# Edge aggregation of a graph network: gathers ahead of their stage, VectorE work by four tiles

### Which function is being tuned?

```python
xW = (x @ W).reshape(n, heads, out_ch)
e = leaky_relu(sum(xW * a_src)[src] + sum(xW * a_dst)[dst], 0.2)
w = exp(e - segment_max(e, dst)[dst])
z = segment_sum(w, dst)
out = segment_sum(xW[src] * (w / z[dst]), dst) + bias
```

### Which lines change?

- Slots come in units of four tiles, cut from new buffers and from buffers that others own: the network's state `xT` and its normed copy `xn`, 3.2 MB each. `park` copies both to DRAM during `table_rows`, `back` copies them back during `aggregate`. All `slots` gathers are issued in the weight stage, in each of the five attention layers: 32, 96, 76, 116 and 92, where it was 0, 48, 24, 40 and 28.
- A `lent` unit is used once: later gathers go round the other slots alone. So gather g, from `slots` on, waits until tile g - (slots - lent) is summed. Lent are 48 slots in the second, fourth and fifth attention layer, none in the others.
- One-hots, the scaling of heads on VectorE, the copy of weights beside the rows, and the loads of block numbers are done for four tiles at once. In the first attention layer VectorE scales two heads, not one, and ScalarE two, not three, and three pairs of PSUM banks are used, not two.
- The weights now stand beside the rows in every layer, so that the separate narrow matmul of the weights falls away.
- `fill` is written in `table_rows`, behind each tile's scores, and read by ScalarE's queue into one buffer that serves as L and B.

```diff
 EB = 1
-HOT, TB = 12, 4
+HB, TB = 3, 4
...
+        L = s.sb("L", [TT, CT, 128, H])
         d0 = s.sb("d0", [TT, CT, H])
-        Z, B = [s.sb(x, [TT, CT, H, 128]) for x in ("Z", "B")]
-        L = s.sb("L", [TT, CT, H, 128]) if spare is None else spare[0:TT, 0:CT, :].unsqueeze(2)
+        Z = s.sb("Z", [TT, CT, H, 128])
+        B = L[:, :, :, :].rearrange("p c q h -> p c h q")
...
-                for t in range(T):
-                    pool.indirect_dma_start(fill[:, :], bass.IndirectOffsetOnAxis(ap=G.first_at[:, t:t + 1], axis=0),
-                                            AL[:, t, H:2 * H], None).then_inc(dmoved, 16)
-                pool.wait_ge(dmoved, 16 * T)
                 for g in range(CT):
                     pool.indirect_dma_start(d0[:, g, :], None, fill[:, :],
                                             bass.IndirectOffsetOnAxis(ap=G.tile_first[:, g:g + 1], axis=0)).then_inc(dgot, 16)
-                for g in range(CT):
-                    at = g * TT * 128
-                    pool.dma_start(dT[:, g, :, :], fill[at:at + TT * 128, :].rearrange("(t q) h -> t q h", t=TT)).then_inc(dload, 16)
-                if sums:
-                    for g in range(sums.slots):
-                        sums.gather(pool, g)
+                for g in range(sums.slots):
+                    sums.gather(pool, g)
...
             def _(act):
+                for g in range(CT):
+                    at = g * TT * 128
+                    act.dma_start(L[:, g, :, :], fill[at:at + TT * 128, :].rearrange("(t q) h -> t q h", t=TT)).then_inc(dload, 16)
...
                     for h in range(H):
-                        ins = v.tensor_tensor_scan(L[:, g, h, :], G.keep[:, g, :], dT[:, g, :, h], d0[:, g, h:h + 1], ALU.mult, ALU.add)
...
                     c(ins)
                 if loops:
-                    c(v.tensor_tensor(flat(Z), flat(Z), flat(B), ALU.subtract))
+                    c(v.tensor_tensor(Z[:, :, :, :], Z[:, :, :, :], B, ALU.subtract))
                     for g in range(CT):
                         ins = v.tensor_tensor(B[:, g, :, :], B[:, g, :, :], G.ends_run[:, g, :].unsqueeze(1).to_broadcast([TT, H, 128]),
                                               ALU.mult)
                     ins.then_inc(tail, 1)
                 else:
-                    v.tensor_tensor(flat(Z), flat(Z), flat(B), ALU.subtract).then_inc(tail, 1)
+                    v.tensor_tensor(Z[:, :, :, :], Z[:, :, :, :], B, ALU.subtract).then_inc(tail, 1)
 
 
 class EdgeSums:
 
 
-    def __init__(self, G, s, table, W, H, TW, acc, slots, room=None):
-        self.G, self.table, self.W, self.H, self.TW, self.acc, self.slots = G, table, W, H, TW, acc, slots
+    def __init__(self, G, s, table, W, H, TW, acc, slots, rooms=(), lent=()):
+        self.G, self.table, self.W, self.H, self.TW, self.acc = G, table, W, H, TW, acc
         self.HT = TW.shape[2] if H else 0
         self.WH = W + self.HT
         self.wide = self.WH > 512
-        self.banks = 2 if self.wide else 5
+        self.banks = 3 if self.wide else 5
         self.C = W // H if H else W
-        self.split = 0 if H == 1 else 1 if self.wide else H // 2
-        width = self.WH if self.wide else W
-        if room is None:
-            self.R = s.sb("R", [128, slots, width])
-        else:
-            self.R = room[:, 0:slots * width].rearrange("p (u w) -> p u w", u=slots)
-        self.hot = [s.sb(f"hot{j}", [128, P]) for j in range(HOT)]
-        self.got = [s.sem(f"got{j}") for j in range(slots)]
+        self.split = 0 if H <= 1 else H // 2
+        four = TB * self.WH
+        self.units = [room[:, i * four:(i + 1) * four].rearrange("p (u w) -> p u w", u=TB)
+                      for room in list(lent) + list(rooms) for i in range(room.shape[1] // four)]
+        self.lent = TB * sum(room.shape[1] // four for room in lent)
+        for i in range(slots // TB):
+            self.units.append(s.sb(f"R{i}", [128, TB, self.WH]))
+        self.slots = TB * len(self.units)
+        self.hot = [s.sb(f"hot{j}", [128, TB, P]) for j in range(HB)]
+        self.got = [s.sem(f"got{j}") for j in range(self.slots)]
         self.summed, self.put, self.hot_done, self.tails, self.low, self.high = [s.sem("edge_" + x) for x in (
             "summed", "put", "hot", "tails", "low", "high")]
 
+    def at(self, g):
+        ring = self.slots - self.lent
+        return (g, 0) if g < self.slots else (self.lent + (g - self.slots) % ring, 1 + (g - self.slots) // ring)
+
+    def row(self, g):
+        u = self.at(g)[0]
+        return self.units[u // TB][:, u % TB, :]
+
+    def free(self, eng, g):
+        if g >= self.slots:
+            eng.wait_ge(self.summed, g - (self.slots - self.lent) + 1)
+
     def gather(self, pool, g):
-        u = g % self.slots
-        if g >= self.slots:
-            pool.wait_ge(self.summed, g - self.slots + 1)
-        pool.indirect_dma_start(self.R[:, u, 0:self.W], None, self.table[:, :],
-                                bass.IndirectOffsetOnAxis(ap=self.G.edges[:, g, 0:1], axis=0)).then_inc(self.got[u], 16)
+        self.free(pool, g)
+        pool.indirect_dma_start(self.row(g)[:, 0:self.W], None, self.table[:, :],
+                                bass.IndirectOffsetOnAxis(ap=self.G.edges[:, g, 0:1], axis=0)).then_inc(self.got[self.at(g)[0]], 16)
 
     def landed(self, eng, g):
-        eng.wait_ge(self.got[g % self.slots], 16 * (g // self.slots + 1))
+        u, turn = self.at(g)
+        eng.wait_ge(self.got[u], 16 * (turn + 1))
 
     def scalar(self, act, g):
         if not self.H:
             return
-        u, W, C = g % self.slots, self.W, self.C
-        if self.wide and g % TB == 0:
-            if g >= self.slots:
-                act.wait_ge(self.summed, g + TB - self.slots)
-            act.activation(self.R[:, u:u + TB, W:self.WH], self.TW[:, g:g + TB, :], ACT.Copy).then_inc(self.tails, 1)
+        r, C = self.row(g), self.C
         self.landed(act, g)
         for h in range(self.split, self.H):
-            ins = act.activation(self.R[:, u, h * C:(h + 1) * C], self.R[:, u, h * C:(h + 1) * C], ACT.Copy, scale=self.TW[:, g, h:h + 1])
+            ins = act.activation(r[:, h * C:(h + 1) * C], r[:, h * C:(h + 1) * C], ACT.Copy, scale=self.TW[:, g, h:h + 1])
         ins.then_inc(self.high, 1)
 
-    def one_hot(self, v, g):
-        if g >= HOT:
-            v.wait_ge(self.summed, g - HOT + 1)
-        v.tensor_tensor(self.hot[g % HOT][:, :], self.G.iota[:, :], self.G.edges[:, g, 2:3].bitcast(F32).to_broadcast([128, P]),
+    def one_hots(self, v, b):
+        if b >= HB:
+            v.wait_ge(self.summed, (b - HB + 1) * TB)
+        v.tensor_tensor(self.hot[b % HB][:, :, :], self.G.iota[:, :].unsqueeze(1).to_broadcast([128, TB, P]),
+                        self.G.edges[:, b * TB:(b + 1) * TB, 2:3].bitcast(F32).to_broadcast([128, TB, P]),
                         ALU.is_equal).then_inc(self.hot_done, 1)
 
-    def scale(self, v, g):
-        if self.split:
-            self.landed(v, g)
-            r = self.R[:, g % self.slots, 0:self.split * self.C].rearrange("p (h c) -> p h c", h=self.split)
-            v.tensor_tensor(r, r, self.TW[:, g, 0:self.split].unsqueeze(2).to_broadcast([128, self.split, self.C]), ALU.mult).then_inc(self.low, 1)
-
-    def add(self, v, g):
-        b = v.value_load(self.G.bucket[0:1, ts(g, 1)], min_val=0, max_val=T - 1)
+    def scale(self, v, b):
+        if not self.H:
+            return
+        g, n = b * TB, self.split
+        four = self.units[self.at(g)[0] // TB]
+        self.free(v, g + TB - 1)
+        v.tensor_copy(four[:, :, self.W:self.WH], self.TW[:, g:g + TB, :]).then_inc(self.tails, 1)
+        if n:
+            for j in range(TB):
+                self.landed(v, g + j)
+            r = four[:, :, 0:n * self.C].rearrange("p t (h c) -> p t h c", h=n)
+            v.tensor_tensor(r, r, self.TW[:, g:g + TB, 0:n].unsqueeze(3).to_broadcast([128, TB, n, self.C]), ALU.mult).then_inc(self.low, 1)
+
+    def targets(self, nc, b):
+        _, blocks_of = nc.values_load_multi_w_load_instructions(
+            self.G.bucket[0:1, ts(b, TB)], engines=[mybir.EngineType.DVE], min_val=0, max_val=T - 1,
+            skip_runtime_bounds_check_because="a count of at most T - 1 comparisons that hold")
+        return blocks_of
+
+    def add(self, v, g, b):
         k = g % self.banks
         v.wait_ge(self.summed, g + 1)
         if g:
@@ -2490,26 +2507,23 @@
             v.tensor_tensor(to, to, self.G.PS[0:P, k, 0:self.WH], ALU.add).then_inc(self.put, 1)
 
     def tensor(self, pe, g):
-        u, k, half = g % self.slots, g % self.banks, self.WH // 2
-        pe.wait_ge(self.hot_done, g + 1)
+        r, k, half, b = self.row(g), g % self.banks, self.WH // 2, g // TB
+        hot = self.hot[b % HB][:, g % TB, :]
+        pe.wait_ge(self.hot_done, b + 1)
         if self.H:
-            if self.wide:
-                pe.wait_ge(self.tails, g // TB + 1)
+            pe.wait_ge(self.tails, b + 1)
```

(120 more changed lines are left out.)

### What does the profiler show before the change?

The page is one execution under the profiler, slowest core; times in us unless marked ns, Lnnn a source line. Parts: engine busy times, 40 slices in busy tenths (PEclk is TensorE's granted clock), DMA queues, the critical chain, the costliest instruction groups (busy, mean ns, idle before and its releaser), DMA issues. The chain is left out here.

```text
span 9860.6 us, 111181 instructions
## 1 busy us (share of the span) xinstructions
PE 7015.3 (71%) x31462; PEld 4409.3 (45%) x31462; DVE 5254.3 (53%) x12836; ACT 2744.5 (28%) x6151; POOL 3596.0 (36%) x3597
## 2 busy tenths in 40 slices
PE   6868565997686598499758739947457549847756
PEld 6833333444454465367545426624223235523344
DVE  7841675224888455501277655456389577643221
ACT  0122000222576133122234404312232224422211
POOL 3716574002375376210337637701100127700111
PEclk5589798998898697699879959868789879978878
DMA  4200332102475433044233333400000033310022
GB/s 110 69 6 13 96 105 68 37 30 62 138 204 142 113 104 86 28 140 166 79 112 108 98 102 114 102 3 15 29 1 0 28 112 99 104 26 5 7 67 80
DMA packets 439940, 740.63 MB, mean 75 GB/s; under 512 B 172477, under 2 KB 268699, under 8 KB 437425
## 3 DMA queue, kind: packets, MB, share of 16 engines
q0 software_dynamic: 182080, 437.26, 16.4%
q1 hardware_dynamic: 239123, 276.05, 9.0%
q10 hardware_dynamic: 18136, 20.19, 0.6%
HBM read 659.96 MB, written 72.93 MB: 74 GB/s over the span
## 5 line engine op out<-in xcount | busy, mean ns | idle before, releaser
L2448 POOL DMA_INDIRECT R<-table,edges x1248 | 1208.9, 969 | 617.3 <-issue 245.6
L2490 DVE TENSOR_TENSOR acc<-acc,PS 125x256 f32 (+4 forms) x2080 | 883.9, 425 | 913.2 <-PE PS L2512 694.2
L2448 POOL DMA_INDIRECT room<-table,edges x832 | 801.8, 964 | 464.3 <-PE PS L2512 281.5
L2511 PEld LDWEIGHTS PS<-TW,hot 128*125 128x125 f32 x3328 | 574.2, 199 | 780.7 <-DVE hot L2470 426.2
L2520 PE MATMUL PS<-iota_b,ident_b 128*128 128x500 bf16 x2160 | 851.7, 401 | 6.8 <-PEq L71 6.8
L2464 ACT ACTIVATE R<-R,TW 128x128 f32<-128x128 f32 (+1 forms) x1664 | 611.4, 419 | 416.6 <-DMA R<-table,edges 409.4
L2470 DVE TENSOR_TENSOR hot<-iota,edges 128x125 f32<-128x125 f32 x2496 | 708.5, 285 | 31.4 <-PEq L71 30.5
L2512 PE MATMUL PS<-R,hot 128*125 128x256 f32 x1664 | 604.1, 447 | 154.8 <-issue 73.9
L2511 PE MATMUL PS<-TW,hot 128*125 128x1 f32 (+3 forms) x3328 | 558.5, 238 | 204.8 <-ACT room L2464 75.8
L2268 PE MATMUL PS<-S,hotT 125*128 125x100 bf16 (+1 forms) x6240 | 349.7, 214 | 454.7 <-DVE hotT L2375 443.8
L2464 ACT ACTIVATE room<-room,TW 128x64 f32<-128x64 f32 x1664 | 477.9, 339 | 540.5 <-DMA room<-table,edges 537.3
(11 more groups left out here) (705 smaller groups left out, 13284.2 us busy)
## 6 DMA issues: line engine op xcount, KB each, us to landing
rowb<-slo_row SPq DMA_DIRECT2D x260, 250.0 KB
W<-in_L_ffn_W1p SPq DMA_DIRECT2D x32, 1024.0 KB
W<-in_L_ffn_W2p SPq DMA_DIRECT2D x32, 1024.0 KB
near<-dst_row SPq DMA_DIRECT2D x98, 256.0 KB
R<-table,edges POOLq DMA_INDIRECT x1248, 2.8
W<-in_L_ffn_w SPq DMA_DIRECT2D x16, 1024.0 KB
room<-table,edges POOLq DMA_INDIRECT x832, 2.8
hib<-hi_mask SPq DMA_DIRECT2D x260, 50.0 KB, 5.9
```

The costliest lines, as they stand in the source:

```text
L2448: pool.indirect_dma_start(self.R[:, u, 0:self.W], None, self.table[:, :], bass.IndirectOffsetOnAxis(ap=self.G.edges[:, g, 0:1], axis=0)).t ...
L2490: v.tensor_tensor(to, to, self.G.PS[0:P, k, 0:self.WH], ALU.add).then_inc(self.put, 1)
L2511: pe.matmul(self.G.PS[0:P, k, self.W:self.WH], self.hot[g % HOT][:, :], self.TW[:, g, :], start=True, stop=True)
```

### How fast was the old version?

| | |
|---|---|
| profiled execution, and its span | 9862.32 us, 9860.6 us |
| busy share: TensorE, VectorE, GpSimd, ScalarE | 71%, 53%, 36%, 28% |
| aggregation of the layer with 512 features | 520 us from 2595 us on |
| the other four with weights | 475, 495, 475 and 490 us from 3425, 5150, 5925 and 8145 us on |
| the weight stages ahead of these five | about 200, 172, 185, 163 and 175 us |

### What was expected?

GpSimd's gather issue was taken to set the end of every aggregation. A gain of 230 us less about 135 us given back made about 95 us net, so 9770 us, 8 in 10 between 9695 and 9840.

### Did it help?

New time over old: 1.0048, so close to no change.

The changed kernel takes 9914.4 us (median of 8 runs, 9908.86 to 9920.08), beside 9867.02 us for the one before on the same chip: a ratio of 1.0048, 95% interval [1.0037, 1.0059]. It is slower by 47 us, where 95 us less had been forecast.

The account below looks back on a forecast made before the run.

Parts of the forecast that it names:

- the price of a gather, 1.25 us: All six aggregations: GpSimd issues one gather every 1.25 us, 0.94 us busy and 0.30 us issue.
- off the path: Aggregations: one-hots, scales and register loads by four and the dropped narrow matmul only speed up eating tiles gathered ahead.
- the window of 520 us: Widest aggregation: 416 gathers at 1.25 us make its length of 520 us, with TensorE busy 440 and VectorE 434 us.
- 272 more gathers ahead: Weight stages: 272 more tiles gathered before the aggregations begin, worth 340 us.
- lent slots: Second, fourth, fifth layer: first late gather waits until 49 tiles are summed, losing about 33 us each, 100 in all.
- 10 us in the widest layer: Widest layer's aggregation: it comes near VectorE's pace and loses 10 us more of the gain.
- the sum: Aggregations: gain of 230 us; weight and table stages: about 135 us given back; net gain about 95 us.
- give back 55 us: Weight stages: matmuls slow beside gathers, 361 in 50 us, not 505; one-head stages cost about 40 us, four-head some 15.
- The four-head loops: Four-head weight stages: extra gathers slow their matmuls, costing some 15 us together.
- fills: Table stages: fills of 1.19 us, 25 in a row, now end the stage, costing 5 to 8 us in each of five.
- the copies of `xT` and `xn`: Table stages: parking 6.4 MB ahead of the stores on the same queue costs 10 to 20 us in each of three.
- The rival: Weight and table stages grow 50 us each as copies and 116 gathers crowd row broadcasts: 9900 us; chance of slower 0.06.

### Why was the prediction wrong: the work by four tiles was on the path, through GpSimd?

**The main cause.** GpSimd's gathers set the pace of every aggregation, and the change made the gathers themselves slower. The prediction took the price of a gather, 1.25 us, from the timeline of the kernel before, held it fixed, and called everything that VectorE does by four tiles "off the path". That is the step that failed: the work by four was put at nothing, and it cost some 80 us. A four-tile one-hot is one VectorE operation of 0.67 us with two inputs in SBUF. In the second layer the 79 gathers that start during one last 1.23 us in the mean and up to 1.43 us, instead of 0.95 us. Between the starts of two gathers lay 1.26 to 1.27 us in the mean in the aggregations of rows of 256 before the change, and 1.29 to 1.33 us after it. Over the gathers of the six aggregations (the convolution, then the five layers) that is 13 + 0 + 16 + 22 + 17 + 13 = 81 us (rise of the spacing times the gathers; the widest layer's spacing did not move). Three runs show it from three sides:

- One-hots by four put alone into the kernel before made it 57 us slower (9927.6 us beside 9870.6 us).
- VectorE put back to single tiles in the changed kernel took 49 us off (9865.0 us), level with the kernel before (the widest layer kept its operations by four).
- The same four-tile one-hots, reading the row of numbers from PSUM instead of SBUF, took 78 us off (9836.6 us). That is 0.35% faster than the kernel before, which is the side that was forecast. No gather of the second layer then lasts over 0.96 us.

The last one also says why: not the length of the operation alone, but a second input in SBUF. The Trainium skill, "GPSIMD Engine Reference", 8. Key points, states that GpSimd shares its SBUF interfaces with VectorE and that they contend when a VectorE instruction has two SBUF inputs or runs in a 2-port mode. By that rule, the traces agree: the gather of 1.34 us stands beside a one-hot with two SBUF inputs, the one of 0.95 us beside the same with one. With single tiles of 0.28 us the kernel before hardly paid: its longest gather in the second layer took 1.06 us. The same operations put back into the changed kernel often stand four in a row, and no gather of the second layer took longer than 1.06 us either. In the four-head layers four single scalings follow, and beside them 45 and 5 gathers still lasted over 1.1 us (up to 1.73 us); why they do is open.

The rows of the kernel before held a first sign of it. The prediction read the window of 520 us as the widest aggregation; it holds 404 of the 416 gathers, which is 1.287 us each and not 1.25 us, and the whole aggregation took 549 us. Even there GpSimd did not keep the pace that it shows in a single row.

**The gain.** The prediction put 272 more gathers ahead at 340 us, took off 100 us for lent slots, which are not used again, so that the first late gather has to wait until 49 tiles are summed, and 10 us in the widest layer. The count was right, and the wait for lent slots came out at 33.6 + 33.1 + 40.0 = 107 us (first late gather 39.9, 39.0 and 46.7 us into the aggregation, 6.3, 5.9 and 6.7 us before). In the widest layer 24 us were lost, not 10, so that term was mis-sized too: VectorE is busy 465 of 535 us there, and the last addition comes 38.1 us behind the last gather, not 14.4 us. 346 us (the 272 gathers at each layer's own spacing before the change) - 107 - 24 - 81 = 134 us; the trace has 128 us, where the sum said 230 us. The 81 us are the missing term, and the largest error in the gain.

**The weight stages.** The prediction let them give back 55 us, because their matmuls go slower beside gathers (361 in 50 us, not 505). They gave back 116 us: the mechanism was right for the one-head layers, and the size was half. The matmul loops grew by 22.0, 9.8, 18.0, 29.9 and 20.8 us. For the one-head layers, 40 us were forecast and 40 us came. With most of the 250 KB row broadcasts of these stages left out, their loops take 91 us with the extra gathers and 96 to 98 us without, some 7 us of which are a wait that the changed kernel does not have. So they lose to gathers and broadcasts side by side, most likely on the shared DMA engines. The four-head loops had been put at 15 us together and grew by 61 us. About 11 us of each remain with the broadcasts left out; some half of that arises in the first 48 matmuls, beside the four broadcasts that were kept, and the cause of the rest stays open. A further 11 us were not forecast at all. The subtraction that ends a weight stage reads buffer B, which is now a view of L with a stride of the number of heads. The one of 104x2048 elements takes 3.79 us instead of 2.29 us, the one of 104x512 elements at one head 0.69 us as before. The ends of two four-head stages grew by 5 and 6 us.

**The table stages.** The prediction let fills (spreading the target scores to DRAM) and the copies of `xT` and `xn` give back some 80 us there. They gave back 50 us. With the old slots and no copies to DRAM they were still 26 us longer than before, which is the price of the fill behind the scores (forecast: 25 to 40 us). The two copies cost the rest, 2 us in the first layer and 11 us in each of the other two that park, where 10 to 20 us each had been forecast. Of the 142 us between the forecast (95 us less) and the measured time (47 us more), 102 us thus lie in the gain and 31 us in what was given back.

**The rival** of the prediction, 9900 us, had the right side for another reason: copies and gathers crowd the row broadcasts, and table and weight stages grow too much. Against a gain of 230 us that takes some 260 us given back. They gave back 50 + 116 = 166 us, about 30 us more than the sum's 135 us. Alone that would have left the kernel faster: with the one-hots' numbers in PSUM it kept its long weight stages (211.6, 176.2, 220.2, 195.8 and 193.8 us) and was faster than before. The one-hots decide the sign.

### What carries over to other kernels?

An engine whose issue rate sets the pace has a price per instruction that other engines can raise, so before a change calls another engine's work "off the path", look at what the two share. Where GpSimd issued the gathers here, short VectorE operations, or one input in PSUM, cost it less than fewer long ones with two inputs in SBUF. And work moved ahead into another stage is paid there if it slows what that stage waits for: the 272 gathers moved were worth 346 us, and 100 us of it came back as longer loops in the weight stages.

### What did the runs show of the hardware?

- An indirect DMA of 128 rows mostly kept GpSimd busy for 0.94 to 0.96 us. With a 0.67 us VectorE operation with two SBUF inputs beside it, one of the second layer took up to 1.46 us. The same operation with one of the inputs in PSUM took 0.67 us as well and left the gather at 0.94 to 0.96 us.
- A VectorE one-hot over four tiles saves VectorE's own time (0.67 us instead of four times 0.28 us), and yet the kernel took 57 us longer where it was the only difference.
- A one-head weight stage did its 1248 matmuls in 91 us with 73 gathers beside them and no row broadcasts, and in 170 us with the broadcasts and all 116 gathers, at a DMA share of 0.64 to 0.67. So the loop slowed down while the share of busy DMA time was far from 1.
